# A fused two-layer cross-attention kernel: the rounding of two weight blocks on ScalarE is cut in halves around a PSUM eviction

## The chip, the cores and the metric

The kernel runs as one program on all 8 NeuronCores of a Trainium2 chip. The metric is the device time in microseconds (us) of the slowest core. Each core has TensorE (PE, with its weight load shown apart as PEld), VectorE (DVE), ScalarE (ACT), GpSimd (POOL) and SyncE (SP, whose queue issues the loads). Every engine runs its own instructions in order, and the engines wait for each other by semaphores.

## The reference

Per core the input is 128 of the 1024 rows of `x`, with the 256 context rows that belong to them. Two layers of cross-attention (16 heads of 128 columns) and an MLP are followed by a grouped attention with another set of weights. The part that matters here is the pair of layers:

```python
h = _layer_norm(x, ln_scale, ln_offset)
qh = (h @ wq + bq).reshape(b, q_len, H, K)
kh = (kv_in @ wk + bk).reshape(b, t, H, K)      # + one learned key per head
vh = (kv_in @ wv + bv).reshape(b, t, H, K)      # + one learned value per head
weights = softmax(qh @ kh^T / sqrt(K))
x = x + (weights @ vh) @ wo + bo
```

The keys and values of both layers are made from the same context, so those of the second layer don't depend on the first layer's result. The query of the second layer does: it needs the layer norm of the new `x`.

## The kernel before, in words

The heads are worked on in pairs. A pair is a job; `G` numbers the 16 jobs, 0 to 7 for the first layer and 8 to 15 for the second. `J` numbers the 16 blocks of key and value weights in the same way. One block is 128 x 1024 numbers: 512 columns for the keys, then 512 for the values, and `half` is 512.

Products that need more precision than one pass are made of three matmuls: both operands are split into a rounded part ("hi", type fp32r) and the rest ("lo"). For the key and value weights ScalarE makes `wkvh` by a copy that rounds (`weights_hi`, line 567), and GpSimd then makes `wkvl`, the raw block less `wkvh` (`split_wkv`, line 415), and right after it a row `vrow` (`value_row`, line 407). The semaphore `wkv_hi` goes from ScalarE to GpSimd, `wkv_lo` from GpSimd to TensorE and to the load queue. Raw and split blocks have rings of three.

What an engine does in which order is written out by hand, one block of code per engine. In jobs 1 to 7 ScalarE rounds block `G + 3`, so block 9 in job 6 and block 10 in job 7. In each job ScalarE runs the two exponentials (`exps`, line 604), the hi part of the next query (`query_hi`), the hi part of the last attention output (`output_hi`, tile `Oh`, line 595), the output weights (`woh`, line 573), the hi part of new keys (`key_hi`, line 546), `weights_hi`, and `turned_out` (line 612), which moves the turned probabilities from the PSUM tile `PTb` to the SBUF tile `PT`. TensorE writes `PTb` in `turn_probs` (line 1083) and reads `PT` in `sum_values` (line 1097, result `Ob`). In most jobs TensorE runs `sum_values` for the job before. Job 7, the last of a layer, runs it twice: `sum_values(6)` near its start, and `sum_values(7)` right behind its own `turn_probs` and `output(6)`.

Between the layers the orders are these.

- ScalarE: output hi of job 7, `weights_hi(11)`, `key_hi(9)`, `key_hi(10)`, one half of the turned `h` (`h_turned`), `weights_hi(12)`, `key_hi(11)`, the query's hi part of job 8.
- GpSimd: `split_wkv(9)`, `split_wkv(10)`, `learned_keys(1)` (lines 424 and 426), `split_wkv(11)`, and then `deviation(1)` (line 433), the layer norm's `rstd`; each split has its `vrow` behind it. `split_wkv(12)` comes after that.
- VectorE: `moments`, `value_out(9)`, `normal(1)` (tile `xn`, line 806, which waits for `rstd`), `key_lo(10)` (tile `keys_lo`, line 768), `value_out(10)`, the other half of the turned `h`.
- TensorE: `sum_values(7)`, key job 9, `output(7)`, value job 9, key job 10, value job 10, the turning of `xn`, key job 11, `query(8)`, value job 11, `scores(8)`.

Key job 11 on TensorE waits for two things besides its bank: `wkv_lo` for block 11, and `k_lo`, which says that VectorE has read the keys of job 10 out of the bank `Kb`:

```python
else:
    pe.wait_ge(wkv_lo, J)

pe.wait_ge(k_lo, J)
```

Of the kernel before, what the change touches and what calls it, by code (L numbers as in the profile page):

```python
# [15 lines left out]
ACT = mybir.ActivationFunctionType  # L16
# [7 lines left out]
KC = D // P  # L24
# [7 lines left out]
NG = H // HG  # L32
GC = HG * K
# [6 lines left out]
NKV = 2 * KC * GC  # L40
NPKV = NKV + 2 * GC
NQ, NO = KC * GC, HG * D
RAW_KV, SPLIT_KV = 3, 3
# [32 lines left out]
def key_value_jobs(G):  # L76


    if G < NG - 1:
        return [("V", G + 1), ("K", G + 2)], [], [], [], []  # L80
    if G == NG - 1:
        return [("V", 8)], [("K", 9)], [("V", 9), ("K", 10), ("V", 10)], [("K", 11)], [("V", 11)]
    order = [("K", 12), ("V", 12), ("K", 13), ("V", 13), ("K", 14), ("K", 15), ("V", 14), ("V", 15)]
    return [order[G - NG]], [], [], [], []


def early_splits(G):

    if G < NG:
        return [G + 3] if G else []  # L90
    return {8: [13], 10: [14], 11: [15]}.get(G, [])
# [14 lines left out]
def build(nc, first_d, wkv_d, wq_d, wo_d, rows_d, mask_d, w1_d, w2_d, gw_d, gmask_d, out_d):  # L106
    with ExitStack() as es:
# [3 lines left out]
        def sbs(name, n, shape, dt=F32):  # L111
            return [sb(f"{name}{i}", shape, dt) for i in range(n)]
# [4 lines left out]
        def sem(name):  # L117
            return es.enter_context(nc.semaphore(name))
# [16 lines left out]
        wkv = [wkv_ring[:, i * NPKV:(i + 1) * NPKV] for i in range(RAW_KV)]  # L135
        wkvh, wkvl = sbs("wkvh", SPLIT_KV, [P, NKV], F32R), sbs("wkvl", SPLIT_KV, [P, NKV], F32R)
# [73 lines left out]
        wkv_hi, wkv_lo, vrow_ready = sem("wkv_hi"), sem("wkv_lo"), sem("vrow_ready")  # L210
# [33 lines left out]
        def landed(J):  # L244

            return wkv_in[J % RAW_KV], (J // RAW_KV + (1 if J % RAW_KV else 0)) * 16
# [292 lines left out]
        def _(act):  # L539
            def key_hi(J):  # L540
                act.wait_ge(k_done, J + 1)

                if J >= RING:
                    act.wait_ge(scored, J - RING + 1)
                i = J % RING * HG
                act.activation(keys_hi[:, i:i + HG, 0:S], Kb[:, :, :], ACT.Copy).then_inc(k_hi, 1)  # L546

            def key_weights_hi(J):
                act.wait_ge((wk1_in, wk2_in, wk3_in)[J - 1], 16)
                act.activation(wkvh[J % SPLIT_KV][:, 0:KC * GC], wkv[J % RAW_KV][:, 0:KC * GC],  # L550
                               ACT.Copy).then_inc(wk_hi, 1)

            def value_weights_hi(J):
                if J == 1:
                    act.wait_ge(wv1_in, 16)
                else:
                    act.wait_ge(*landed(J))
                act.activation(wkvh[J % SPLIT_KV][:, KC * GC:NKV], wkv[J % RAW_KV][:, KC * GC:NKV],
                               ACT.Copy).then_inc(wkv_hi, 1)

            def weights_hi(J):
                act.wait_ge(*landed(J))

                if J > SPLIT_KV:
                    act.wait_ge(k_done, J - SPLIT_KV + 1)
                    act.wait_ge(v_done, J - SPLIT_KV + 1)
                act.activation(wkvh[J % SPLIT_KV][:, :], wkv[J % RAW_KV][:, 0:NKV], ACT.Copy).then_inc(wkv_hi, 1)  # L567

            def output_weights_hi(G):
                act.wait_ge(wo_in[G % RAW_QO], (G // RAW_QO + 1) * 16)  # L570
                if G >= SPLIT_QO:
                    act.wait_ge(wo_done, G - SPLIT_QO + 1)
                act.activation(woh[G % SPLIT_QO][:, :], wo[G % RAW_QO],
                               ACT.Copy).then_inc(wo_hi, 1)

            def query_hi(G):
                layer, g = divmod(G, NG)
                act.wait_ge(q_done, G + 1)

                if G >= 2:  # L580
                    act.wait_ge(scored, G - 1)
                for h in range(HG):
                    ins = act.activation(Qh[G % 2][:, h, :], Qb[:, h * Q:(h + 1) * Q], ACT.Identity,
                                         bias=col(layer, g * HG + h))
                ins.then_inc(q_hi, 1)

            def output_hi(G):
                layer, g = divmod(G, NG)
                act.wait_ge(pv_done, G + 1)

                if G >= 2:
                    act.wait_ge(wo_done, G - 1)
                for h in range(HG):

                    ins = act.activation(Oh[G % 2][:, h, :], Ob[:, h * Q:(h + 1) * Q], ACT.Identity,
                                         bias=col(layer, C_LV + g * HG + h))
                ins.then_inc(o_hi, 1)

            def exps(G):
                act.wait_ge(max_done, G + 1)  # L600

                act.wait_ge(p_turned, G)
                for h in range(HG):
                    act.activation(prob[:, h, :], Sb[h][:, 0:T1], ACT.Exp, bias=nmax[:, h:h + 1],  # L604
                                   accum_out=sums[:, h:h + 1]).then_inc(exp_done, 1)

            def turned_out(G):
                act.wait_ge(p_turned, G + 1)

                if G >= 2:  # L610
                    act.wait_ge(pv_done, G - 1)
                act.activation(PT[G % 2][:, :, :, :], PTb[:, :, :, :], ACT.Copy).then_inc(pt_out, 1)  # L612

            def h_turned(n, scale, offset):

                act.wait_ge(xn_turned, KC * n + 1)
                act.activation(hT[:, 0, :], turned_rows(n, 0), ACT.Identity, scale=cols[:, scale:scale + 1],
                               bias=cols[:, offset:offset + 1]).then_inc(h_out, 1)
# [18 lines left out]
            for G in range(GROUPS):  # L637
                mid, before, late, turning, last = key_value_jobs(G)
                exps(G)
                if G % NG < NG - 1:  # L640
                    query_hi(G + 1)
                if G % NG:
                    output_hi(G - 1)
                if 0 < G < LAST:
                    output_weights_hi(G)
                if G == 0:
                    value_weights_hi(2)
                    key_weights_hi(3)
                for kind, J in mid:
                    if kind == "K":  # L650
                        key_hi(J)
                if G == 0:
                    turned_out(G)
                    output_weights_hi(G)
                    value_weights_hi(3)
                if G < NG:
                    for J in early_splits(G):
                        weights_hi(J)
                if G:
                    turned_out(G)  # L660
                if G >= NG:
                    for J in early_splits(G):
                        weights_hi(J)
                if G == NG - 1:
                    output_hi(G)
                if G == NG - 1:
                    weights_hi(LATE_SPLITS[0])
                    key_hi(9)
                    key_hi(10)
                    h_turned(1, NCOL + C_LS, NCOL + C_LO)  # L670
                    weights_hi(LATE_SPLITS[1])
                    key_hi(11)
                    query_hi(NG)
# [743 lines left out]
```

## Time and profile before

| what | before |
|---|---|
| median of 3 runs | 174.96 us |
| the three runs | 158.19, 175.22, 174.96 us |
| the profiled execution, its time | 158.54 us |
| its span on the slowest core (core 6) | 156.7 us |
| spans of the 8 cores | 156.2 to 156.7 us |
| PE busy | 148.3 us (95%) |
| ACT busy | 105.0 us (67%) |
| POOL busy | 80.6 us (51%) |
| DVE busy | 104.2 us (66%) |

The span runs from the first to the last instruction of one execution. The time of that execution is 1.84 us longer than the span. All rows below are of core 6 and of that one execution. Busy shares are means over the whole span; a row that ends in brackets gives the idle time of the engine just before it and who ended it.

### The profile page before, as it was taken

The numbers are of one execution on the slowest core, as the hardware profiler recorded it, in microseconds if no ns is written. First come the engines' busy times: TensorE is split into PE (matmuls) and PEld (weight loads), VectorE is DVE, ScalarE is ACT, GpSimd is POOL, SyncE is SP. The second block draws the span as 40 slices with busy tenths as digits, with TensorE's granted clock in tenths as the row PEclk, the third lists the DMA queues.
The fourth block names the chain that finished last, engine by engine and source line by source line (L and its number), as shares of the span: only waits on it lengthen the run. The fifth ranks groups of instructions, "written<-read, shape, count | busy, mean of one in ns | idle before, by whom it ended". The sixth has DMA issues, their size and how long they took to land.

```text
span 156.7 us, 3631 instructions; the slowest of 8 cores (156.2 to 156.7 us)
## 1 busy us (share of the span) xinstructions
PE 148.3 (95%) x1248; PEld 136.6 (87%) x1248; DVE 104.2 (66%) x327; ACT 105.0 (67%) x289; POOL 80.6 (51%) x85
## 2 busy tenths in 40 slices
PE   6899999999999999999999999999999999699980
PEld 5579999999999989999999999999898998476750
DVE  0368967977858777475688877787732028999953
ACT  3247877796595968525594978678338748999920
POOL 4146654371552828955349476990007999800001
PEclk9999999999999999999999999999999999999997
DMA  5999999999896789980987444199100000000000
GB/s 120 230 287 318 291 316 362 295 342 312 265 286 162 213 237 232 262 245 15 247 254 152 112 138 133 29 249 284 46 4 0 0 0 2 2 4 0 4 0 33
DMA packets 8946, 25.42 MB, mean 162 GB/s; under 512 B 1120, under 2 KB 1376, under 8 KB 8672
## 3 DMA queue, kind: packets, MB, share of 16 engines
q1 hardware_dynamic: 8928, 25.19, 56.4%
q8 instruction: 10, 0.16, 0.5%
q14 instruction: 8, 0.07, 0.2%
HBM read 25.05 MB, written 0.13 MB: 161 GB/s over the span
## 4 chain that ended last, share of the span: by engine, by line
PE 71%; DMA 10%; ACT 9%; DVE 3%; issue 2%; SPq 2%; POOL 0%; POOLq 0%; ACTq 0%; DVEq 0%
DMA wkv_ring<-wkv_dram 10%; PE Ob L1097 9%; PE Qb L1060 8%; ACT wqo_ring L710 5%; PE PTb L1083 4%; PE Vb L1002 4%; PE Kb L1002 4%; PE Kb L1003 4%; PE Vb L1004 4%; PE Kb L1004 4%; PE Vb L1003 4%; PE Sb L1002 2%; PE Wb L1002 2%; PE Sb L1004 2%; PE Sb L1003 2%; PE Wb L1003 2%
## 5 line engine op out<-in xcount | busy, mean ns | idle before, releaser
L415 POOL TENSOR_TENSOR wkvl<-wkv_ring,wkvh 128x1024 fp32r<-128x1024 f32 (+1 forms) x15 | 32.7, 2177 | 36.2 <-ACT wkvh L567 31.6
L604 ACT ACTIVATE prob<-Sb,nmax 128x257 f32<-128x257 f32 x32 | 14.9, 471 | 10.1 <-DVE nmax L750 10.1
L546 ACT ACTIVATE keys_hi<-Kb 128x512 fp32r<-128x512 f32 x16 | 9.7, 604 | 14.3 <-PE Kb L1004 11.8
L1002 PE MATMUL Vb<-wkvh,cTl 128*128 128x256 f32 x60 | 18.0, 299 | 0.0
L1002 PE MATMUL Kb<-cTh,wkvl 128*128 128x256 f32 x60 | 17.4, 290 | 0.0
L1097 PE MATMUL Ob<-PT,values 128*128 128x128 f32 x124 | 16.8, 278 | 0.4 <-ACT PT L612 0.3
L1060 PE MATMUL Qb<-hT,wqo_ring 128*128 128x128 f32 x128 | 17.1, 276 | 0.0
L1003 PE MATMUL Kb<-cTl,wkvh 128*128 128x256 f32 x60 | 16.9, 281 | 0.0
L1004 PE MATMUL Kb<-cTh,wkvh 128*128 128x256 f32 x60 | 16.8, 281 | 0.0
L1004 PE MATMUL Vb<-wkvh,cTh 128*128 128x256 f32 x60 | 16.8, 280 | 0.0
L1003 PE MATMUL Vb<-wkvl,cTh 128*128 128x256 f32 x60 | 16.8, 280 | 0.0
L1060 PEld LDWEIGHTS Qb<-hT,wqo_ring 128*128 128x128 f32 x128 | 15.6, 191 | 0.6 <-DMA wqo_ring<-wq_dram 0.6
L710 ACT ACTIVATE wqo_ring<-wqo_ring,gnmax 128x256 f32<-128x256 f32 x32 | 15.8, 503 | 0.4 <-DVE gnmax L932 0.3
L1097 PEld LDWEIGHTS Ob<-PT,values 128*128 128x128 f32 x124 | 15.1, 192 | 0.9 <-ACT PT L612 0.8
L768 DVE TENSOR_TENSOR keys_lo<-Kb,keys_hi 128x512 fp32r<-128x512 f32 x16 | 11.0, 689 | 5.9 <-ACT keys_hi L546 5.9
L407 POOL TENSOR_TENSOR vrow<-wkv_ring 128x256 f32<-128x256 f32 x16 | 12.3, 769 | 2.1 <-DMA wkv_ring<-wkv_dram 2.1
L755 DVE RECIPROCAL rsum<-sums 128x2 f32<-128x2 f32 x16 | 2.7, 166 | 15.8 <-ACT prob L604 15.8
L567 ACT ACTIVATE wkvh<-wkv_ring 128x1024 fp32r<-128x1024 f32 x12 | 12.7, 1057 | 0.7 <-DMA wkv_ring<-wkv_dram 0.7
L433 POOL TENSOR_TENSOR rstd<-rstd,minus_half 128x1 f32<-128x1 f32 x4 | 2.5, 633 | 20.5 <-DVE rstd L799 20.5
L750 DVE TENSOR_REDUCE nmax<-Sb 128x1 f32<-128x257 f32 x32 | 12.0, 416 | 0.6 <-PE Sb L1004 0.6
L1002 PEld LDWEIGHTS Kb<-cTh,wkvl 128*128 128x128 f32 x60 | 11.3, 189 | 0.2 <-issue 0.2
L1002 PEld LDWEIGHTS Vb<-wkvh,cTl 128*128 128x128 f32 x60 | 11.3, 189 | 0.2 <-DVE kvn L848 0.2
(203 smaller groups left out, 442.9 us busy)
## 6 DMA issues: line engine op xcount, KB each, us to landing
wkv_ring<-wkv_dram SPq DMA_DIRECT2D x12, 768.0 KB, 7.2
wqo_ring<-wq_dram SPq DMA_DIRECT2D x16, 256.0 KB, 6.8
wqo_ring<-wo_dram SPq DMA_DIRECT2D x16, 256.0 KB, 6.5
wkv_ring<-w_dram SPq DMA_DIRECT2D x2, 1024.0 KB, 9.0
wkv_ring<-wkv_dram SPq DMA_DIRECT2D x7, 256.0 KB, 7.8
wkv_ring<-wkv_dram SPq DMA_DIRECT2D x2, 512.0 KB, 8.6
rows<-rows_dram SPq DMA_DIRECT2D x1, 704.0 KB, 11.6
gw<-gw_dram SPq DMA_DIRECT2D x1, 640.0 KB, 8.4
```

The lines of the kernel that those rows point to most:

```text
L407: pool.tensor_tensor(vrow[J % SPLIT_KV][:, :], raw[:, NKV:NKV + GC], raw[:, NKV + GC:NPKV], ALU.subtract).then_inc(vrow_ready, 1)
L415: pool.tensor_tensor(wkvl[i][:, part], wkv[J % RAW_KV][:, part], wkvh[i][:, part].bitcast(F32), ALU.subtract).then_inc(wkv_lo, 1)
L567: act.activation(wkvh[J % SPLIT_KV][:, :], wkv[J % RAW_KV][:, 0:NKV], ACT.Copy).then_inc(wkv_hi, 1)
L604: act.activation(prob[:, h, :], Sb[h][:, 0:T1], ACT.Exp, bias=nmax[:, h:h + 1], accum_out=sums[:, h:h + 1]).then_inc(exp_done, 1)
L710: act.activation(p, p, ACT.Exp, scale=-1.0, bias=gnmax[:, k, g:g + 1], accum_out=gsum[:, k, g:g + 1]).then_inc(g_exp, 1)
L750: ins = dve.tensor_reduce(nmax[:, h:h + 1], Sb[h][:, 0:T1], AX.X, ALU.max, negate=True)
L768: dve.tensor_tensor(keys_lo[:, i:i + HG, 0:S], Kb[:, :, :], keys_hi[:, i:i + HG, 0:S].bitcast(F32), ALU.subtract).then_inc(k_lo, 1)
L1002: pe.matmul(out, w_lo, m_hi, start=first, stop=False)
L1003: pe.matmul(out, w_hi, m_lo, start=False, stop=False)
L1004: return pe.matmul(out, w_hi, m_hi, start=False, stop=final)
L1060: ins = pe.matmul(Qb[:, h * Q:(h + 1) * Q], wk_at(wq[G % RAW_QO], kc, h), hT[:, kc, :], start=(kc == 0), stop=(kc == KC - 1))
L1097: ins = pe.matmul(out, values[:, G % RING, t, h * K:(h + 1) * K], PT[G % 2][:, h, t, :], start=(t == 0), stop=(t == TC - 1))
```

## The change

In jobs 6 and 7 `weights_hi` gets the number of the job and works in three steps: it rounds the key half of block `G + 3`, then runs `turned_out(G)`, then rounds the value half. Only the last of them raises `wkv_hi`. `turned_out` is no longer called behind `weights_hi` in these two jobs. Jobs 0 to 5 and 8 to 15, and the two blocks rounded between the layers (11 and 12), are as before. The split on GpSimd still takes the whole block at once.

```diff
-            def weights_hi(J):
+            def weights_hi(J, between=None):
                 act.wait_ge(*landed(J))
 
                 if J > SPLIT_KV:
                     act.wait_ge(k_done, J - SPLIT_KV + 1)
                     act.wait_ge(v_done, J - SPLIT_KV + 1)
+                half = KC * GC
+                if between is not None:
+                    act.activation(wkvh[J % SPLIT_KV][:, 0:half], wkv[J % RAW_KV][:, 0:half], ACT.Copy)
+                    turned_out(between)
+                    act.activation(wkvh[J % SPLIT_KV][:, half:NKV], wkv[J % RAW_KV][:, half:NKV], ACT.Copy).then_inc(wkv_hi, 1)
+                    return
                 act.activation(wkvh[J % SPLIT_KV][:, :], wkv[J % RAW_KV][:, 0:NKV], ACT.Copy).then_inc(wkv_hi, 1)
...
+                halved = G in (NG - 2, NG - 1)
                 if G < NG:
                     for J in early_splits(G):
-                        weights_hi(J)
-                if G:
+                        weights_hi(J, G if halved else None)
+                if G and not halved:
                     turned_out(G)
```

ScalarE in job 6, from the keys' hi part to the first exponentials of job 7. `wkvh0` is the block 9, `PT0` the turned probabilities of job 6, `prob` the exponentials of job 7. Before:

```order
L546 ACTIVATE keys_hi<-Kb 128x2x256
L567 ACTIVATE wkvh0<-wkv_ring 128x1024
L612 ACTIVATE PT0<-PTb 128x512
L604 ACTIVATE prob,sums<-Sb0,nmax 128x257
L604 ACTIVATE prob,sums<-Sb1,nmax 128x257
```

The same place now:

```order
L546 ACTIVATE keys_hi<-Kb 128x2x256
L569 ACTIVATE wkvh0<-wkv_ring 128x512
L618 ACTIVATE PT0<-PTb 128x512
L571 ACTIVATE wkvh0<-wkv_ring 128x512
L610 ACTIVATE prob,sums<-Sb0,nmax 128x257
L610 ACTIVATE prob,sums<-Sb1,nmax 128x257
```

The eviction `PT0` has moved ahead of the second half of the block, and the second half, which raises `wkv_hi`, now stands behind the eviction.

ScalarE in job 7, from the attention output of job 6 to the block 11. `wkvh1` is the block 10, `PT1` the turned probabilities of job 7, `wkvh2` the block 11. Before:

```order
L595 ACTIVATE Oh0<-Ob,first 128x128 x2
L573 ACTIVATE woh1<-wqo_ring 128x512
L567 ACTIVATE wkvh1<-wkv_ring 128x1024
L612 ACTIVATE PT1<-PTb 128x512
L595 ACTIVATE Oh1<-Ob,first 128x128 x2
L567 ACTIVATE wkvh2<-wkv_ring 128x1024
```

The same place now:

```order
L601 ACTIVATE Oh0<-Ob,first 128x128 x2
L579 ACTIVATE woh1<-wqo_ring 128x512
L569 ACTIVATE wkvh1<-wkv_ring 128x512
L618 ACTIVATE PT1<-PTb 128x512
L571 ACTIVATE wkvh1<-wkv_ring 128x512
L601 ACTIVATE Oh1<-Ob,first 128x128 x2
L573 ACTIVATE wkvh2<-wkv_ring 128x1024
```

Here too the second half of the block, and with it the signal to GpSimd, stands behind the eviction, which itself waits for TensorE's transposes of job 7. The orders of the other engines are unchanged.

## Rows read from the trace of the kernel before

**Rows 1.** The page: span, busy time, and the granted clock of TensorE in 40 slices.

```profile
span 156.7 us, 3631 instructions; the slowest of 8 cores (156.2 to 156.7 us)
...
PE 148.3 (95%) x1248; PEld 136.6 (87%) x1248; DVE 104.2 (66%) x327; ACT 105.0 (67%) x289; POOL 80.6 (51%) x85
...
PEclk9999999999999999999999999999999999999997
```

**Rows 2.** Chain of work that ended last, 57 to 62 us: start, length, what.

```profile
57.89 0.49 ACT PT L612
...
61.61 0.60 ACT PT L612
```

**Rows 3.** Timeline of ACT, jobs 6 and 7, block 12: start, length, operation, idle before.

```profile
56.34 0.60 ACT L546 ACTIVATE keys_hi<-Kb 128x512 fp32r<-128x512 f32 x1 [1.71 <-PE Kb L1004]
56.84 1.05 ACT L567 ACTIVATE wkvh<-wkv_ring 128x1024 fp32r<-128x1024 f32 x1
57.79 0.59 ACT L612 ACTIVATE PT<-PTb 128x512 f32<-128x512 f32 x1
58.37 0.48 ACT L604 ACTIVATE prob<-Sb,nmax 128x257 f32<-128x257 f32 x1
...
59.62 0.63 ACT L595 ACTIVATE Oh<-Ob,first 128x128 fp32r<-128x128 f32 x2 [0.24 <-PE Ob L1097]
60.14 0.63 ACT L573 ACTIVATE woh<-wqo_ring 128x512 fp32r<-128x512 f32 x1
60.66 1.05 ACT L567 ACTIVATE wkvh<-wkv_ring 128x1024 fp32r<-128x1024 f32 x1
...
70.57 1.05 ACT L567 ACTIVATE wkvh<-wkv_ring 128x1024 fp32r<-128x1024 f32 x1
```

**Rows 4.** Timeline of PEld in jobs 6 and 7 and at key job 11.

```profile
58.43 0.97 PEld L1097 LDWEIGHTS Ob<-PT,values 128*128 128x128 f32 x8 [0.47 <-ACT PT L612]
...
60.74 0.46 PEld L1083 LDWEIGHTS PTb<-identity,prob 128*128 128x128 f32 x4
...
62.26 0.97 PEld L1097 LDWEIGHTS Ob<-PT,values 128*128 128x128 f32 x8 [0.32 <-ACT PT L612]
...
70.28 0.19 PEld L1002 LDWEIGHTS Kb<-cTh,wkvl 128*128 128x128 f32 x1 [0.23 <-issue]
```

**Rows 5.** Timeline of PE: last output matmul in job 6, transposes of job 7.

```profile
57.88 0.29 PE L1004 MATMUL Wb<-woh,Oh 128*128 128x256 f32 x1
...
60.84 0.60 PE L1083 MATMUL PTb<-identity,prob 128*128 128x128 f32 x4
```

**Rows 6.** Timeline of DVE: end of job 7's normalization, then between the layers.

```profile
60.43 0.09 DVE L760 DVE_READ_ACCUMULATOR prob<-prob,rsum 128x1 f32 x1
...
68.96 0.60 DVE L806 TENSOR_SCALAR xn<-first,mv,rstd 128x128 f32<-128x128 f32 x2 [0.87 <-POOL rstd L433]
69.48 0.68 DVE L768 TENSOR_TENSOR keys_lo<-Kb,keys_hi 128x512 fp32r<-128x512 f32 x1
```

**Rows 7.** Timeline of POOL from the split of block 9 to rstd.

```profile
57.97 2.37 POOL L415 TENSOR_TENSOR wkvl<-wkv_ring,wkvh 128x1024 fp32r<-128x1024 f32 x1 [2.75 <-ACT wkvh L567]
...
61.79 2.37 POOL L415 TENSOR_TENSOR wkvl<-wkv_ring,wkvh 128x1024 fp32r<-128x1024 f32 x1 [0.75 <-ACT wkvh L567]
64.12 0.75 POOL L407 TENSOR_TENSOR vrow<-wkv_ring 128x256 f32<-128x256 f32 x1
...
65.31 2.40 POOL L415 TENSOR_TENSOR wkvl<-wkv_ring,wkvh 128x1024 fp32r<-128x1024 f32 x1
...
68.37 0.55 POOL L433 TENSOR_TENSOR rstd<-rstd,minus_half 128x1 f32<-128x1 f32 x1
```

**Rows 8.** Load of block 12: the queue's issue, and the page's time to landing.

```profile
61.12 0.33 SPq L316 DMA_DIRECT2D wkv_ring<-wkv_dram  x1
```

```profile
wkv_ring<-wkv_dram SPq DMA_DIRECT2D x12, 768.0 KB, 7.2
```

**Rows 9.** Last stretch: busy time of the engines, granted clock, DMA share, GB/s.

```profile
152.00:156.70 4.70, 0.22 (x2) 0.00 (x0) 1.73 (x5) 0.00 (x0) 0.55 (x1) 0.81 0.08 28
```

## The prediction, made before the changed kernel was run

> **What bounds the kernel now.** I read the page first. TensorE is busy for 148.3 of 156.7 us, and the clock granted to it is full until the last slice [rows 1]. So a change counts only where it moves the start of a matmul that TensorE is waiting for. The chain of waits next: from 57 to 62 us it leaves TensorE twice, both times over ScalarE's rounding of the later weights and the eviction PT behind it [rows 2]. The weight-load timeline gives the sizes: TensorE stands for 0.47 us before the value sums of job 6 and for 0.32 us before those of job 7, each time for PT [rows 4]. These are the two waits that the change touches. Then I looked at who else waits for what the change makes later. The signal to GpSimd comes with the end of the rounding, so the timeline of GpSimd counts as much as that of TensorE. It is the reason for my forecast: from the split of block 10 at 61.79 to the end of rstd at 68.92 GpSimd has no gap: none of its rows from there on names an idle time (the learned keys lie between the row of block 10 and the split at 65.31, the row of block 11 ahead of rstd) [rows 7]. VectorE stands 0.87 us for that rstd, then normalizes, then reads the keys of job 10 out of the bank [rows 6], and key job 11 on TensorE starts 0.12 us after that, with an idle 0.23 us before it [rows 4]. The view calls that releaser "issue", but key_lo(10) ends at 69.48 + 0.68 = 70.16 and the weight load starts at 70.28. So the start of key job 11 hangs on GpSimd already, not on TensorE's own work.
>
> **Job 6, part by part.** The first half starts where the whole began, at 56.84. A 128x512 rounding from SBUF lets the next operation start after 0.52 us (60.14 to 60.66, the output weights); the whole block takes 0.95 that way (56.84 to 57.79) [rows 3]. So two halves cost 2 x 0.52 - 0.95 = 0.09 us more of ScalarE per block. PT(6) moves from 57.79 to 57.36; its transposes were long done. It ends at 57.95, and the sums follow it by 0.05, at 58.00. TensorE's last output matmul before them starts at 57.88 and takes its 0.12 [rows 5], so it is free at 58.00 too: the wait goes entirely, 0.43 us. The second half starts 0.50 after PT (56.34 to 56.84 is such a step behind a PSUM read [rows 3]), at 57.86, and ends at 58.48, where the whole had ended at 57.89. The exponentials of job 7 come at 58.38 in place of 58.37: free. GpSimd gets block 9 some 0.6 us later, and had 0.75 us of idle time before block 10 [rows 7], so this delay alone is covered.
>
> **Job 7, part by part.** The attention output of job 6 waits 0.24 us for the sums [rows 3]; they now come 0.43 earlier, so Oh starts just behind the exponentials, some 0.3 us sooner (0.24 of idle, and the 0.1 by which neighbours overlap: 1.05 - 0.95): 59.3. The output weights then start at 59.8 and the first half at 60.3, done by 60.95. Now PT(7) no longer waits for the weights but for TensorE's transposes, and these for the normalized probabilities. The exponentials did not move, so these are still ready at 60.52 [rows 6]. The transposes' weights were loaded from 60.74 [rows 4]; they can move up to about 60.57 and no further, so 0.17 us. The transposes end at 60.84 + 0.60 - 0.17 = 61.27 [rows 5], PT(7) starts at 61.30 in place of 61.61, and the sums at 61.95 in place of 62.26: 0.31 us gained on TensorE at this point. The second half can only start at 61.80 and ends at 62.42 (length 0.62, nearest row 0.63, the output weights), where the whole block ended at 61.71. This is the term that decides: **the signal for block 10 comes 0.71 us later**. Queued behind it on ScalarE are Oh(7) and block 11, which lose nothing: Oh(7) waits for sums that start at 61.95 and take about a microsecond [rows 4].
>
> **GpSimd and what hangs on it.** Split 9 now runs from about 58.57 (it was 57.97, plus 0.6), its 2.37 and the 0.75 of its row end at about 61.65, so block 10 starts when ScalarE is done, at 62.50 in place of 61.79. Everything behind it is back to back, so split 10, its row, the learned keys, split 11, its row and rstd all move by 0.71: rstd ends at 69.63, VectorE's normalization and key_lo(10) move with it (VectorE was idle for 0.87 us ahead of the normalization, so nothing of its own holds it), key_lo(10) ends at 70.87, and key job 11 starts at 70.99 in place of 70.28. TensorE comes to the turning of xn 0.31 us earlier and waits there instead, and again before key job 11. So its gain is lost and 0.71 us come on top. Behind key job 11 TensorE, ScalarE and VectorE run in lockstep (the chain is TensorE's own work, nearly unbroken, to the end of the layer), and I find no slack that takes the delay back. SyncE: the load of block 12 waits for split 9 and its row and goes out at 61.12; some 0.55 later it lands at about 61.7 + 7.2 = 68.9 [rows 8], still before 70.57, when ScalarE rounds it [rows 3]. The load of block 13 waits for split 10 in the same way and moves by 0.7; its block is rounded a whole job of the second layer later. Both are covered.
>
> **Bounds of the size.** Were PT(7) able to start 0.05 sooner than I say, the delay is 0.65; the lower end is 0.5, if GpSimd's operations gain a tenth or two by meeting VectorE at other times. If the transposes don't move up at all, PT(7) starts at 61.47 and the delay is 0.88. I take 0.71, since weight loads were seen to start 0.05 us (58.38 to 58.43) and 0.12 us (70.16 to 70.28) behind what released them [rows 3, 4, 6]. The sum: 158.54 + 0.71 = 159.25, say **159.2 us**, a span of 157.4. That is 0.4% more. A measurement of this kernel tells 2% from no change, so I call this within 2%.
>
> **The median.** The profiled execution (158.54) is like the shortest of the three runs (158.19); the other two are some 17 us longer, which nothing in this profile explains. My sum moves either kind by the same 0.7. The median given afterwards may be of either kind, which only the range can carry.
>
> **Rivals.**
>
> 1. The split pays. Here the start of key job 11 would not hang on rstd, or GpSimd would catch up. TensorE then keeps 0.31 us: 158.54 - 0.31 = 158.2. For it speak the two waits on PT, the only ones of the kind in this stretch. Against it: the gapless row of GpSimd and the 0.87 us that VectorE waits for rstd. It would need a slack of 0.7 + 0.3 us there, and I see none. Chance 0.08. The Trainium skill (page "Perfetto Trace Analysis", section "Optimizing Scalar/DVE Operations") speaks for this outcome: where ScalarE isn't saturated but makes other engines wait, cutting its instructions up may let work end sooner. By that rule the time would be 158.2; the trace agrees that ScalarE is 67% busy and makes TensorE wait, and disagrees on what the wait is worth.
> 2. Nothing is left of either. The delay of block 10 is only 0.0 to 0.4 us, because the transposes of job 7 come sooner than I think or ScalarE restarts faster after a wait. 158.4 to 158.9. Chance 0.12. Against it: the normalized probabilities can't be ready before 60.52.
> 3. More is lost, 0.95 to 1.6 us: later loads, or block 12 (rounded behind the turned h) holds up the second layer's first keys. 159.5 to 160.2. Chance 0.13. Against it: loads and block 12 have over a microsecond each.
> 4. Slower beyond 2%: TensorE now pauses twice, about 0.45 us before the transposes of xn and 0.6 before key job 11, and its clock falls from 2.4 to 1.2 GHz. Only the last stretch shows a mean below 1, 0.81, after TensorE has had next to nothing to do [rows 9]; the waits of 0.47 and 0.32 us left it full [rows 1, 4]. Were four microseconds of matmuls behind the pause run at half speed, the time would be 159.25 + 4 = 163.2. It decides if the pause is enough to lower the clock. Chance 0.02. The Trainium skill, same page, section "Matmul Optimizations", says that the engine scales its power by how busy it is and that matmuls should come back to back; the clock here stays full over every pause inside the layers.
>
> **How the numbers follow.** My forecast (0.5 to 0.95 us more, 159.0 to 159.5) has 0.65. Between like runs the range would be 158.0 to 160.0. The median of the next runs may as well be one of the longer ones, 174.96 + 0.7 = 175.7, which I hold for 4 in 10. Without these the range would leave out 4 in 10, so it goes from 157.9 to 176.2. By like runs: faster by over 2% 0.01, within 2% 0.96, slower by over 2% 0.03.
>
> **What would show it.** In the changed kernel: PEld's waits before both value sums are gone or under 0.15 us. The eviction of job 7 is idle before it, released by TensorE's transposes. The split of block 10 starts near 62.5 and rstd ends near 69.6. Key job 11 starts near 71.0, with TensorE idle before the turning of xn. The rest is the same with 0.7 us added. I am wrong if rstd comes late and key job 11 doesn't, or if GpSimd's split of block 10 starts before 62.1.

## The result and the profile after

| | before | after |
|---|---|---|
| median of 24 runs | 166.84 us | 175.03 us |
| lowest and highest | 157.97, 175.49 us | 158.87, 175.68 us |
| ratio, like runs with like runs | | 1.0041 (95%: 1.0024 to 1.0058) |

Runs of this program come in two kinds, one near 158 to 159 us and one near 175 us in which some cores have a lower clock (12 of 24 runs before and 17 of 24 after, among these the profiled one, on its cores 2 and 3), so the two medians can't be compared, and the ratio is taken within the first kind. Of those the median went from 158.27 us (12 runs) to 159.07 us (7 runs); by the ratio the change costs about 0.65 us. Within 2%, but clearly slower.

All rows below are of core 6, whose mean granted clock is 0.995 after and 0.994 before: its span is 157.2 us against 156.7. Since the first microseconds differ from one execution to the next (by 0.2 us here), I compare distances from a fixed point: the start of ScalarE's `key_hi` in job 6, at 56.34 us before [rows 3] and at 56.12 after.

First ScalarE in jobs 6 and 7 of the changed kernel, with the columns of before (start, length, operation, idle time before it and who ended it):

```profile
56.12 0.60 ACT L546 ACTIVATE keys_hi<-Kb 128x512 fp32r<-128x512 f32 x1 [1.70 <-PE Kb L1011]
56.61 0.62 ACT L569 ACTIVATE wkvh<-wkv_ring 128x512 fp32r<-128x512 f32 x1
57.13 0.59 ACT L618 ACTIVATE PT<-PTb 128x512 f32<-128x512 f32 x1
57.61 0.63 ACT L571 ACTIVATE wkvh<-wkv_ring 128x512 fp32r<-128x512 f32 x1
...
60.08 0.64 ACT L569 ACTIVATE wkvh<-wkv_ring 128x512 fp32r<-128x512 f32 x1
61.03 0.60 ACT L618 ACTIVATE PT<-PTb 128x512 f32<-128x512 f32 x1 [0.31 <-PE PTb L1090]
61.53 0.62 ACT L571 ACTIVATE wkvh<-wkv_ring 128x512 fp32r<-128x512 f32 x1
```

In job 6 everything closes up. In job 7 ScalarE now stands still for 0.31 us ahead of the eviction, until TensorE's transposes are done, and the second half of block 10 waits behind it. It ends at 62.15, which is 6.03 us behind the fixed point; before, the whole block ended 5.37 behind it (61.71 less 56.34 [rows 3]).

TensorE's weight loads in the changed kernel (the transposes of job 7, the value sums of jobs 6 and 7, the turning of `xn`, key job 11):

```profile
57.77 0.97 PEld L1104 LDWEIGHTS Ob<-PT,values 128*128 128x128 f32 x8
...
60.34 0.42 PEld L1090 LDWEIGHTS PTb<-identity,prob 128*128 128x128 f32 x4 [0.20 <-DVE prob L767]
...
61.68 0.97 PEld L1104 LDWEIGHTS Ob<-PT,values 128*128 128x128 f32 x8
...
69.86 0.14 PEld L1134 LDWEIGHTS Qb<-identity,xn 128*128 128x128 f32 x1 [0.58 <-issue]
...
70.71 0.19 PEld L1009 LDWEIGHTS Kb<-cTh,wkvl 128*128 128x128 f32 x1 [0.53 <-issue]
```

Both waits on PT are gone (0.47 and 0.32 us in [rows 4]). In distance, the sums of job 6 start at 1.65 in place of 2.09, those of job 7 at 5.56 in place of 5.92: 0.44 and 0.36 us gained. But key job 11 starts at 14.59 in place of 13.94, that is 0.65 us later. TensorE now stands 0.58 us before the turning of `xn`, where it didn't stand before, and 0.53 us before key job 11, where it stood 0.23 [rows 4].

Why is seen on GpSimd, from the split of block 9 to rstd:

```profile
58.32 2.39 POOL L415 TENSOR_TENSOR wkvl<-wkv_ring,wkvh 128x1024 fp32r<-128x1024 f32 x1 [3.33 <-ACT wkvh L571]
...
62.23 2.39 POOL L415 TENSOR_TENSOR wkvl<-wkv_ring,wkvh 128x1024 fp32r<-128x1024 f32 x1 [0.83 <-ACT wkvh L571]
...
65.76 2.39 POOL L415 TENSOR_TENSOR wkvl<-wkv_ring,wkvh 128x1024 fp32r<-128x1024 f32 x1
...
68.80 0.56 POOL L433 TENSOR_TENSOR rstd<-rstd,minus_half 128x1 f32<-128x1 f32 x1
```

The split of block 9 is 0.57 us later than before in distance, and its delay is covered by the idle time before block 10. The split of block 10 is at 6.11 in place of 5.45 and waits for ScalarE's second half (L571); from there the row is gapless as it was [rows 7], and rstd is at 12.68 in place of 12.03. Both are 0.65 to 0.66 us later.

The chain of waits of the same stretch (start, length, what), which in the kernel before ran over the evictions and TensorE [rows 2], now runs over GpSimd and VectorE until key job 11:

```profile
62.23 2.39 POOL wkvl L415
64.61 0.70 POOL vrow L407
...
68.85 0.52 POOL rstd L433
...
70.00 0.61 DVE keys_lo L775
```

The clock did not fall over the pauses. This row has the busy times of the engines in the stretch with both, the granted clock (1.00), the DMA share and GB/s:

```profile
69.50:70.80 1.30, 0.55 (x3) 0.36 (x3) 1.30 (x4) 0.57 (x2) 0.00 (x0) 1.00 0.42 142
```

### The profile page after: what moved, and what is told of

It reads as the page before. It is cut to its first block, busy times and chain, and to the rows that moved or that the text cites. A ratio compares the mean times of both kernels' runs of the same rounds, so it can differ in the third digit from the quotient of the medians.

```text
span 173.2 us, 3633 instructions; the slowest of 8 cores (156.3 to 173.2 us)
## 1 busy us (share of the span) xinstructions
PE 166.4 (96%) x1248; PEld 157.2 (91%) x1248; DVE 107.8 (62%) x327; ACT 107.4 (62%) x291; POOL 80.1 (46%) x85
## 4 chain that ended last, share of the span: by engine, by line
PE 89%; DVE 5%; DMA 3%; issue 1%; POOL 1%; POOLq 0%; SPq 0%; DVEq 0%
PE Qb L1067 10%; PE Ob L1104 10%; PE PTb L1090 5%; PE Kb L1009 5%; PE Kb L1010 5%; PE Vb L1011 5%; PE Vb L1010 5%; PE Kb L1011 5%; PE Vb L1009 5%; DMA first<-first_dram 3%; PE Sb L1009 3%; PE Sb L1010 2%; PE Sb L1011 2%; PE Wb L1009 2%; PE Wb L1010 2%; PE Wb L1011 2%
## 5 line engine op out<-in xcount | busy, mean ns | idle before, releaser
L1067 PE MATMUL Qb<-hT,wqo_ring 128*128 128x128 f32 x128 | 19.7, 306 | 0.0
L1104 PE MATMUL Ob<-PT,values 128*128 128x128 f32 x124 | 19.5, 309 | 0.0
L1009 PE MATMUL Vb<-wkvh,cTl 128*128 128x256 f32 x60 | 19.5, 326 | 0.0
L1067 PEld LDWEIGHTS Qb<-hT,wqo_ring 128*128 128x128 f32 x128 | 18.4, 221 | 0.1
L1104 PEld LDWEIGHTS Ob<-PT,values 128*128 128x128 f32 x124 | 17.9, 223 | 0.2
L717 ACT ACTIVATE wqo_ring<-wqo_ring,gnmax 128x256 f32<-128x256 f32 x32 | 15.8, 499 | 0.3 <-DVE gnmax L939 0.2
L1009 PEld LDWEIGHTS Kb<-cTh,wkvl 128*128 128x128 f32 x60 | 13.2, 220 | 0.4 <-issue 0.3
L1010 PEld LDWEIGHTS Vb<-wkvl,cTh 128*128 128x128 f32 x60 | 13.2, 221 | 0.0
L1010 PEld LDWEIGHTS Kb<-cTl,wkvh 128*128 128x128 f32 x60 | 13.2, 220 | 0.0
L1009 PEld LDWEIGHTS Vb<-wkvh,cTl 128*128 128x128 f32 x60 | 13.2, 220 | 0.0
L1011 PEld LDWEIGHTS Kb<-cTh,wkvh 128*128 128x128 f32 x60 | 13.2, 220 | 0.0
```

What stands on the lines that cost most here:

```text
L717: act.activation(p, p, ACT.Exp, scale=-1.0, bias=gnmax[:, k, g:g + 1], accum_out=gsum[:, k, g:g + 1]).then_inc(g_exp, 1)
L1009: pe.matmul(out, w_lo, m_hi, start=first, stop=False)
L1010: pe.matmul(out, w_hi, m_lo, start=False, stop=False)
L1011: return pe.matmul(out, w_hi, m_hi, start=False, stop=final)
L1067: ins = pe.matmul(Qb[:, h * Q:(h + 1) * Q], wk_at(wq[G % RAW_QO], kc, h), hT[:, kc, :], start=(kc == 0), stop=(kc == KC - 1))
L1104: ins = pe.matmul(out, values[:, G % RING, t, h * K:(h + 1) * K], PT[G % 2][:, h, t, :], start=(t == 0), stop=(t == TC - 1))
```

## The experiments

The theory: key job 11 hangs on GpSimd's unbroken row, and the one thing that costs time is the late signal of block 10 in job 7. Rivals: (A) two instructions per rounding are what costs; (B) the lateness of block 9 costs too; (C) the start of key job 11, or what lies behind it, is TensorE's own. Every run is compared with runs of the kernel before on the same chip. "Distance" is from the start of `key_hi` in job 6 to the weight load of key job 11 on core 6, two rows of the timeline; but for cores 2 and 3 of the changed kernel (14.50 and 14.49) every core of every run is within 0.03 us of it.

| run | distance | ratio (95%) |
|---|---|---|
| before | 13.94 | |
| the change | 14.59 | 1.0041 (1.0024 to 1.0058) |
| halves in job 6 only | 14.16 | 1.0012 (1.0003 to 1.0020) |
| halves in job 7 only | 14.80 | 1.0042 (1.0030 to 1.0053) |
| the change, GpSimd in halves too | 13.77 | 0.9976 (0.9965 to 0.9987) |
| the change, row of block 11 behind rstd | 14.30 | 1.0029 (1.0010 to 1.0048) |
| job 6 only, row of block 9 first | 13.65 | 0.9980 (0.9961 to 0.9999) |
| before, all rows first | 13.79 | 1.0038 (1.0019 to 1.0056) |
| the change, all rows first | 13.90 | 1.0037 (1.0018 to 1.0056) |
| job 6 only, all rows first | 13.48 | 1.0014 (0.9997 to 1.0030) |
| the change, row of block 9 first | 14.59 | 1.0043 (1.0023 to 1.0064) |
| job 6 only, row 9 first, learned keys late | 13.43 | 0.9969 (0.9949 to 0.9989) |
| before, learned keys late | 13.78 | 0.9989 (0.9973 to 1.0005) |

**One job alone.** The edit of the first run, and of the second:

```diff
-                halved = G in (NG - 2, NG - 1)
+                halved = G == NG - 2
```

```diff
-                halved = G in (NG - 2, NG - 1)
+                halved = G == NG - 1
```

> Only job 6 has the halves; job 7 rounds block 10 whole, with its eviction behind. Distances count from the start of ScalarE's key_hi of job 6 to the weight load of key job 11: 13.94 us before, 14.59 with the change in both jobs. Theory (GpSimd's gapless row sets key job 11, and the late signal of block 10 in job 7 is the loss): block 9's signal comes 0.6 us late but falls into GpSimd's idle 0.75 us, block 10's is not late, so the distance is 13.75 to 13.95 and the ratio 0.998 to 1.000. Rival A (what costs is that a rounding is made of two instructions): half of the loss, ratio 1.002, distance 14.2 to 14.3. Rival B (the lateness of block 9 costs as much as that of block 10): ratio 1.002 to 1.004.

> Only job 7 has the halves. Theory: the whole loss is here, and a little more than with both, since job 6 no longer brings the attention output and the transposes forward: the eviction of job 7 starts at its transposes, the signal of block 10 comes 0.8 to 0.9 us late, distance 14.75 to 14.85, ratio 1.005 to 1.0055. Rival A (two instructions per rounding): half of the loss, ratio 1.002. Rival B (both blocks' lateness counts): ratio 1.002.

Job 7 alone loses 0.86 us of distance, more than both together, as the theory has it; its ratio, 1.0042, is a little under the 1.005 that was expected, with 1.005 inside the interval. In job 7 alone the idle time ahead of the eviction is shorter, but all of it comes later:

```profile
61.12 0.60 ACT L618 ACTIVATE PT<-PTb 128x512 f32<-128x512 f32 x1 [0.18 <-PE PTb L1090]
61.62 0.62 ACT L571 ACTIVATE wkvh<-wkv_ring 128x512 fp32r<-128x512 f32 x1
```

`key_hi` of job 6 starts at 56.00 in this run, so the second half ends at 62.24, 6.24 behind it. Rivals A and B, which both ask for half of the loss in this run (1.002), fall.

Job 6 alone should not have lost, and it did: 14.16 in place of 13.75 to 13.95. By itself this would nearly fit rival A (14.2 to 14.3), so it needs a cause of its own. Two timelines of this run, GpSimd and VectorE, show a thing I had not reckoned with:

```profile
60.49 0.74 POOL L407 TENSOR_TENSOR vrow<-wkv_ring 128x256 f32<-128x256 f32 x1
61.18 2.85 POOL L415 TENSOR_TENSOR wkvl<-wkv_ring,wkvh 128x1024 fp32r<-128x1024 f32 x1
```

```profile
60.56 1.22 DVE L798 TENSOR_TENSOR wol<-wqo_ring,woh 128x512 fp32r<-128x512 f32 x1
```

The split of block 10 did start 0.22 us earlier in distance (5.23 in place of 5.45), but took 2.85 us in place of 2.37. VectorE's lo part of the output weights (`wol`) took 1.22 in place of 0.68. The reading of these rows: it comes in 0.07 us behind GpSimd's row and waits for it, and then the split waits for `wol`. The run with row 9 first, below, tests it.

**GpSimd in halves too.** ScalarE's order is that of the change; only the signal and the split differ:

```diff
-                    act.activation(wkvh[J % SPLIT_KV][:, 0:half], wkv[J % RAW_KV][:, 0:half], ACT.Copy)
+                    act.activation(wkvh[J % SPLIT_KV][:, 0:half], wkv[J % RAW_KV][:, 0:half],
+                                   ACT.Copy).then_inc(wkv_half, 1)
...
+                if J in (9, 10):
+                    keys = slice(0, KC * GC)
+                    pool.wait_ge(wkv_half, J - 8)
+                    pool.tensor_tensor(wkvl[i][:, keys], wkv[J % RAW_KV][:, keys], wkvh[i][:, keys].bitcast(F32),
+                                       ALU.subtract)
                 pool.wait_ge(wkv_hi, J)
-                part = slice(KC * GC if J in HALVED else 0, NKV)
+                part = slice(KC * GC if J in HALVED + (9, 10) else 0, NKV)
```

> The change as it is, with ScalarE's order untouched, but GpSimd also subtracts blocks 9 and 10 in two halves, the first on a signal of its own behind the first half of the rounding. Theory: while ScalarE evicts, GpSimd is at the first half, so split 10 ends some 0.4 us earlier than before the change, rstd with it, and TensorE keeps what it gained: distance 13.5 to 13.65, ratio 0.997 to 0.998. Rival A (extra instructions on ScalarE): ratio stays at 1.004 or above, since two more instructions are added on GpSimd. Rival C (TensorE's pause itself, or what comes behind key job 11, is the loss): no better than 1.002.

The time turns from 1.0041 to 0.9976, with one instruction more for each of the two blocks on GpSimd. Rivals A and C fall with it. The distance is 13.77, not 13.5 to 13.65. Here too GpSimd was held up, but only by the second of the two meetings: GpSimd's row was over at 60.41, `wol` started first, by 0.07 us, and took its usual 0.68, and the first half of block 10, behind it, took 1.75 us where the second took 1.30.

```profile
60.60 0.68 DVE L805 TENSOR_TENSOR wol<-wqo_ring,woh 128x512 fp32r<-128x512 f32 x1
```

```profile
60.67 1.75 POOL L417 TENSOR_TENSOR wkvl<-wkv_ring,wkvh 128x512 fp32r<-128x512 f32 x1 [0.26 <-ACT wkvh L575]
62.38 1.30 POOL L421 TENSOR_TENSOR wkvl<-wkv_ring,wkvh 128x512 fp32r<-128x512 f32 x1
```

**The row of block 11 behind rstd.** This leaves ScalarE and block 10 as they are in the change and shortens what lies between block 10 and rstd:

```diff
-            split_wkv(LATE_SPLITS[0])
+            split_wkv(LATE_SPLITS[0], False)
             deviation(1)
+            value_row(LATE_SPLITS[0])
```

> The change as it is, and on GpSimd the value row of block 11 (0.7 us) stands behind rstd in place of ahead of it. Nothing on ScalarE differs. Theory: rstd comes 0.7 us earlier than in the changed kernel, which is where it was before: distance 13.9 to 14.05, ratio 0.9995 to 1.001. Rivals A and C: rstd earlier by 0.7 us but key job 11 and the time as in the changed kernel, ratio 1.004.

rstd came 0.68 us earlier in distance (12.00 in place of 12.68), but key job 11 only 0.29 (14.30). GpSimd's row now starts 0.06 us ahead of `xn`, and the two operations take 1.02 us in place of 0.60 [rows 6]:

```profile
68.67 1.02 DVE L815 TENSOR_SCALAR xn<-first,mv,rstd 128x128 f32<-128x128 f32 x2 [1.18 <-POOL rstd L434]
```

```profile
68.61 0.73 POOL L407 TENSOR_TENSOR vrow<-wkv_ring 128x256 f32<-128x256 f32 x1
```

The 0.42 us by which `xn` is longer is what key job 11 lacks of the 0.68, to within 0.03. So key job 11 does follow rstd, less what this meeting takes back. The ratio, 1.0029, missed the 1.0010 at most that I expected.

**Is it a collision?** For block 9 alone, with the halves in job 6 only, the row goes ahead of the split:

```diff
+                row_first = J == 9
+                if row_first:
+                    value_row(J)
                 pool.wait_ge(wkv_hi, J)
...
-                value_row(J)
+                if not row_first:
+                    value_row(J)
```

> Halves in job 6 only, and GpSimd makes the value row of block 9 ahead of the split of block 9, in idle time, in place of behind it. In the run with halves in job 6 alone the split of block 10 started 0.21 us earlier than before the change and took 2.84 us in place of 2.37. Theory P (GpSimd and VectorE, when VectorE's operation has two SBUF inputs, wait for each other whole: row 9 held up the output weights' lo part, and that then held up split 10): without the row there, the lo part takes 0.68, split 10 takes 2.4 and key job 11's distance from key_hi of job 6 is 13.6 to 13.75, ratio 0.998 to 0.9990. Rival Q (split 10 took longer because ScalarE or the loads were at the same block): it still takes 2.8, distance 14.1, ratio 1.001.

VectorE's operation is back at 0.68, the split of block 10 at 2.42, and the distance at 13.65. Of the 0.51 us gained against the run without this edit, 0.12 are the split's earlier start (5.11 in place of 5.23), since it no longer has the row ahead of it, and 0.43 its length:

```profile
60.19 0.68 DVE L802 TENSOR_TENSOR wol<-wqo_ring,woh 128x512 fp32r<-128x512 f32 x1
```

```profile
60.69 2.42 POOL L418 TENSOR_TENSOR wkvl<-wkv_ring,wkvh 128x1024 fp32r<-128x1024 f32 x1 [0.52 <-ACT wkvh L577]
```

Theory P holds, and rival Q (2.8 us and 14.1 still) falls. With it falls what was left of rival A: with two instructions for block 9, key job 11 now starts earlier than in the kernel before (13.65 against 13.94). The same edit with the halves in both jobs asks whether the collision, which is there in the changed kernel too, is part of its loss:

> The change in both jobs, and the value row of block 9 alone ahead of its split on GpSimd. Theory: the lo part of the output weights of job 7 takes 0.68 us again in place of 1.22, but that was never waited for; block 10's signal still comes late from ScalarE, so the distance to key job 11 stays at 14.55 to 14.6 and the ratio at 1.004. Rival P2 (the change loses because row 9 and VectorE meet): distance back to 13.9 or less, ratio 1.000 or below.

The collision, in which `wol` took 1.22 us from 60.72 in the changed kernel, is gone (0.68), the distance is still 14.59 and the ratio 1.0043. So it was no part of the loss of the change itself: there `wol` is over at 61.94, and the split of block 10 is signalled only at 62.15.

**All rows first.** The same edit with `row_first = J > 3`, on the kernel before, on the change, and on job 6 alone.

> The kernel before, ScalarE untouched, with the value rows of blocks 4 to 15 made ahead of their splits on GpSimd. Theory: the row of block 10 falls into idle time, so rstd comes at least 0.7 us earlier and key job 11 then starts when TensorE and key_lo(10) let it, distance 13.7 to 13.8, ratio 0.998 to 0.9995. Rival C (the start of key job 11 is TensorE's own): distance 13.94, ratio 1.000.

> The change in both jobs, with the value rows of blocks 4 to 15 ahead of their splits. Theory: rstd is no longer what key job 11 hangs on, so TensorE keeps the 0.3 to 0.4 us that the earlier evictions give, distance 13.4 to 13.5, ratio 0.9955 to 0.9975, and 0.002 better than the kernel before with the same rows. Rival A (two instructions per rounding cost): no better than the kernel before with rows first, or worse by 0.001.

> Halves in job 6 only, with the value rows of blocks 4 to 15 ahead of their splits. Theory: as with halves in both jobs, since the eviction of job 7 starts at its transposes either way: distance 13.4 to 13.5, ratio 0.9955 to 0.9975. Rival A: better than both halves by 0.0006 (one instruction's 0.09 us).

The distances of the first and the third are as expected (13.79, 13.48). That of the second is 13.90, since block 10's signal still sets rstd: the 14.59 less the 0.69 of the one row that left the path. I had taken rstd to be free there, and it isn't. All three times missed: each is slower than its distance says, the kernel before with rows first by 1.0038. The loss shows in job 13, far behind. In the kernel before with rows first, timelines of VectorE, GpSimd and the weight loads:

```profile
101.49 1.83 DVE L766 TENSOR_SCALAR prob<-prob,rsum 128x256 f32<-128x256 f32 x2
```

```profile
102.28 0.61 POOL L465 MEMSET Vz<- 128x288 f32 x2
102.96 0.73 POOL L470 COPY Vz<-kvn 128x32 f32<-128x32 f32 x4
```

```profile
103.37 0.42 PEld L1087 LDWEIGHTS PTb<-identity,prob 128*128 128x128 f32 x4 [0.93 <-DVE prob L766]
```

The same normalization in the kernel before, whose first MEMSET comes at 103.92:

```profile
102.36 0.62 DVE L762 TENSOR_SCALAR prob<-prob,rsum 128x256 f32<-128x256 f32 x2
```

A row no longer stands between block 15 and GpSimd's preparation of the last attention, so the MEMSETs start 0.79 us behind the normalization of job 13 in place of 1.56, and fall on it. The normalization takes 1.83 us in place of 0.62 (1.55 for the first of its two operations, 0.36 for the second), and TensorE waits 0.93 us. The step between the transposes of jobs 12 and 13 grew from 5.07 to 6.06 us. It is so in all three runs with rows first (1.81 to 1.83 us) and in none of the others (0.62). Which of GpSimd's operations holds VectorE there is open: in the kernel before, the normalization lies wholly beside two GpSimd TENSOR_SCALARs (98.45 to 103.98) and isn't held. And no run moved the row of block 15 alone, so this cause is read from rows, not tested.

**A version that beats both.** Halves in job 6 only and row 9 first, and the learned keys behind `xn`:

```diff
-            learned_keys(1)
             split_wkv(LATE_SPLITS[0])
             deviation(1)
             pool.wait_ge(xn_ready, KC * 2)
+            learned_keys(1)
```

> Halves in job 6 only, row 9 ahead of its split, and GpSimd's two learned-key operations (0.5 us) behind the layer norm's xn in place of ahead of split 11. Theory: rstd 0.5 us earlier than in the run without the last step, so key job 11 hangs on the keys of job 10 alone: distance 13.4 to 13.5, ratio 0.996 to 0.9975. Rival C: distance and ratio as without the last step, 13.64 and 0.998.

> The kernel before, with only the learned-key operations behind xn. Theory: distance 13.75 to 13.8, TensorE's own work, ratio 0.9985 to 0.9995; with e10 it gives what halving job 6 is worth where rstd is not waited for: 0.3 to 0.35 us. Rival A: nothing between the two.

The first has the lowest ratio of all, 0.9969, with an interval wholly below 1 (it overlaps that of the run with GpSimd in halves). The distances, 13.43 and 13.78, are 0.35 us apart: that is what the earlier evictions are worth where TensorE doesn't wait for what hangs on rstd. (The two differ in the place of row 9 too, but in neither does TensorE stand before the turning of `xn` or before key job 11.) The ratios, 0.9969 and 0.9989, have about the same difference (0.3 us), but their intervals overlap; the distances carry this point. In the faster kernel the gap before key job 11 is gone; its row has no bracket:

```profile
56.38 0.60 ACT L550 ACTIVATE keys_hi<-Kb 128x512 fp32r<-128x512 f32 x1 [1.71 <-PE Kb L1015]
```

```profile
69.81 0.19 PEld L1013 LDWEIGHTS Kb<-cTh,wkvl 128*128 128x128 f32 x1
```

## Why the prediction was right in its mechanism and wrong in its number

**The step that failed is "The median", with the base of the sum.** The sum puts its 0.71 us on 158.54, the time of the profiled execution, and the result, 159.2 us, stands beside a given median of 174.96. Read as a movement this says 9% faster, and the kernel became slower. The measured median is 175.03 us, 15.8 us from the point. It lies inside the range only because the range was drawn over both scales, 157.9 to 176.2; that is no merit of the sum. Two of the three runs shown were near 175, and yet such a median got only 4 in 10. A point on the scale of the given median, 174.96 + 0.7 = 175.7, stood in my own text and would have been 0.7 us off. The number that could be forecast from the profile was the ratio: 1 + 0.71 / 158.54 = 1.0045, measured 1.0041 (1.0024 to 1.0058).

**Job 6: held.** Forecast 0.43 us at the sums, measured 0.44; block 9's signal 0.6 us late and covered, measured 0.57 and covered. The two halves take 0.52 and 0.53 us from start to start, as set down.

**Job 7: held, with small errors.** Transposes up by 0.17: measured 4.22 in place of 4.40 in distance, 0.18. The eviction of job 7 starts at 4.91 in place of 5.27, so 0.36 earlier where I had 0.31. Block 10's signal 0.71 late: measured 0.66. My term was 0.05 us too large, because the transposes ended a little sooner than I took them to (4.88 in place of 4.93 in distance). I had named this very case among the bounds, with 0.65.

**GpSimd, VectorE and TensorE behind it: held.** rstd 0.65, key job 11 0.65. Nothing behind took the delay back: at the transposes of job 15 it is 0.70 (57.30 in place of 56.60 in distance). GpSimd's operations kept their lengths in the changed kernel.

**Not seen: the collision.** I allowed "a tenth or two" for GpSimd's operations meeting VectorE's. In the stretch of the sum, one meeting costs 0.42 to 0.54 us (`xn` 1.02 less 0.60, `wol` 1.22 less 0.68), and in job 13 it cost 1.21. In the changed kernel `wol` and GpSimd's row did meet; it cost nothing only because nobody waited for `wol`. That the delay came out near the forecast in spite of this is luck, as far as this term goes. In the run with job 6 alone it turned an expected gain into a loss.

**Rivals.** That the split pays did not come (1.0041 in place of a gain). It holds only under its condition, a slack at rstd; the last two runs show it with 0.35 us. The lower clock did not come either: the granted clock is 1.00 over the pauses, and no row shows matmuls behind a pause at half speed, so the four microseconds that this rival reckoned with rest on no run. "Nothing left" and "more is lost" did not come.

## What to carry to other kernels

An engine that cuts an operation in two delays everyone who waits for the second piece: before moving anything between the pieces, follow that signal to its reader and count the reader's idle time behind it. If the reader is gapless up to something that the bounding engine needs, let it start on the first piece, or leave the operation whole. And a forecast of so small a change belongs on the ratio, and its point on the scale of the median that it will be read against.

## What the hardware showed beside

GpSimd and VectorE hold each other up, and either can be the one that waits. `wol` (both operands in SBUF) took 1.22 us in place of 0.68 when it started 0.07 us behind a GpSimd operation on SBUF of 0.74 us, whose length did not change. When `wol` started first it kept its 0.68, and the GpSimd split 0.07 us behind it took 1.75 in place of 1.30; a whole split with `wol` in front took 2.85 in place of 2.39. `keys_lo`, with one operand in PSUM, took 0.67 to 0.69 on this core in every run, with GpSimd at work or not. The Trainium skill (page "SBUF — State Buffer", section "Who interferes with whom") says that the two share a pair of ports as an exclusive lock, and that a VectorE instruction with two SBUF inputs contends with a GpSimd one that reads SBUF. The rows of `wol` agree.

Two other operations have one tensor in SBUF and scalars beside it: `xn` took 1.02 in place of 0.60 (0.76 for the first of its two operations, 0.34 for the second), and the normalization of job 13 1.83 in place of 0.62. That they were held is measured; by which rule is not shown here.

The distances repeat within 0.03 us over the cores of one execution (cores 2 and 3 of the changed kernel excepted), while the times of like runs spread by 0.9 us. Effects of 0.2 us, which the times hardly resolve, are plain in a distance between two rows.
